# Graph-network kernel on one core: the last stage moved into the block of the edge and node stage, with its buffers

## Chip, cores and metric

The kernel runs on one core of a Trainium2 chip. The metric is the device time of one execution in microseconds; the median of three runs of the kernel before is 1783.41 us (1778.64 to 1785.8).

## What is computed

Two graph layers over 50000 nodes and 50000 edges with 128 channels in float32, each in pre-norm residual form:

```python
h = maximum(layernorm(x), 0)
ef = shifted_softplus(gaussians(edge_weight) @ Wf1 + bf1) @ Wf2 + bf2
agg = segment_sum((h @ W_lin.T)[src] * ef, dst)
x = x + shifted_softplus(agg @ Wm1 + bm1) @ Wm2 + bm2
h = maximum(layernorm(x), 0)
neigh = h[dst] @ W_neigh.T + b_neigh
agg = segment_sum(neigh, src);  count = clip(segment_sum(1, src), 1)
x = x + h @ W_self.T + b_self + agg / count
```

The edges come sorted by `dst`, so the first layer sums runs of neighbours. The second layer sums by `src`, which is not sorted.

## The kernel before

The rows are cut into 98 quads (`QUADS`) of 512. The fast path of the program has three stages, each in a `Block` of its own, in which every engine has its own list of instructions and waits on semaphores. A block ends in a barrier of all engines: each engine branches to the block's end, executes a DRAIN there and counts up a semaphore; POOL, after its own DRAIN, waits for the other four and releases them. In the trace these instructions stand under the line at which the block's `ExitStack` begins (L278, L629, L1194).

*First stage* (L278). Counts, prefix sums and ranks give the position of every edge in an order by bins of 256 source rows; its results are `start_row`, `first_row`, `pos` and `bin_row`, the first row of each bin.

*Edge and node stage* (L629). One software pipeline over the quads, written out by hand in `over_steps`: in step s each engine works on quad s of the edges and on quads up to s - 18 of later phases. POOL gathers source rows (L791, 392 indirect DMAs). SP stores messages and loads windows of them (`win`, L735), DVE makes one-hots (`hot`, L886), PE sums blocks and runs the node network, and `y` (x plus the self term) goes to `y_table` or, for later quads, stays in `y_kept`. The neighbour projection goes to `h_table`, comes back as windows (`hwin`, L758), and is multiplied with the one-hots `hotT` (L921, L1134) into `row_out`. POOL scatters these rows to `row_table` at the positions `pos` (`scatter`, L802, 392 indirect DMAs), each adding 16 to `scattered[par]`. At the end SP waits for its own stores (L780, L781), POOL for all scatters (L814), and the block ends.

*Last stage* (L1194). 98 steps, written out by hand in `over_slots`, one per quad: SP reads two bin starts from `bin_row` into registers (L248) and issues two loads of 64 x 650 elements from `row_table` into one of four row slots, `bin_rows` (L1236), and a load of `y` for five quads of eight (L1246). DVE makes `bin_rel` (L1261) and two-bin one-hots `bin_hot` of 128 x 1280, two buffers (L1264). PE sums with 20 products (L1292; each float32 product stands as two records, 40 a step). DVE makes the inverse counts (L1271, L1274), ACT scales (L1308), POOL adds `y` (L1327), ACT stores the result (L1301). The first loads of this stage must find all scattered rows in `row_table`; before, the barrier between the blocks sees to that.

The slots come free in turn: SP loads a slot again when PE has summed from it three steps before (`f_sum`), DVE rewrites a one-hot buffer when PE has read it two steps before, and ACT, POOL and the stores have four buffers each, taken over from the stage before (`x1`, `nx`, `ys`, `h1s`, `xg`, `comb1`).

Of the kernel before, what the change touches and what calls it, by code (L numbers as in the profile page):

```python
# [8 lines left out]
C = 128  # L9
P = 128  # L10
QT = 4
# [12 lines left out]
MW = C + 1  # L24
# [129 lines left out]
def gnn_kernel(nc, ins, out_dram):  # L154
# [5 lines left out]
    with ExitStack() as ctx:  # L160
# [458 lines left out]
        with nc.If(unfit == 0), ExitStack() as fast:  # L619
# [9 lines left out]
            with ExitStack() as sems:  # L629
# [55 lines left out]
                def by_half(row):  # L685

                    return row.rearrange("p (g h c) -> p h g c", g=2, h=2)
                nlnv, nroot, nsquare, nratio, nfactor, nrstd = (nsmall[:, k, :] for k in range(6))
# [3 lines left out]
                def _(sp):  # L692
# [86 lines left out]
                    for p in range(2):  # L779
                        sp.wait_ge(h1_stored[p], 16 * (QUADS // 2))  # L780
                        sp.wait_ge(y_stored[p], 16 * ((KEPT_FROM + 1 - p) // 2))  # L781

                @block.gpsimd
                def _(pool):
# [28 lines left out]
                    for p in range(2):  # L813
                        pool.wait_ge(scattered[p], 64 * (QUADS // 2))  # L814

                @block.vector
                def _(dve):
# [174 lines left out]
                    over_steps(dve, step)  # L992

                @block.scalar
                def _(act):
# [89 lines left out]
                    over_steps(act, step)  # L1085

                @block.tensor
                def _(pe):
# [101 lines left out]
                    over_steps(pe, step)  # L1190

            with ExitStack() as sems:  # L1194
                def sf(name):
                    return sems.enter_context(nc.semaphore("f_" + name))

                def sf2(name):
                    return [sf(f"{name}{p}") for p in range(2)]

                def sf4(name):
                    return [sf(f"{name}{n}") for n in range(4)]

                rows_loaded, y_loaded, stored = sf4("rows_loaded"), [sf(f"y_loaded{n}") for n in range(8)], sf4("stored")
                f_rel, f_hot, f_sum, f_cap = sf("rel"), sf("hot"), sf("sum"), sf("cap")
                f_rc, f_mean, f_out = sf("rc"), sf("mean"), sf("out")
                bin_rows = sems.enter_context(nc.sbuf_tensor("bin_rows", [P, 4, BT, RW], f32))
                bin_rel = sems.enter_context(nc.sbuf_tensor("bin_rel", [P, BT], f32))
                bin_hot = sems.enter_context(nc.sbuf_tensor("bin_hot", [P, 2, BT, BIN], f32))
                caps = sems.enter_context(nc.sbuf_tensor("caps", [P, 2, 2], f32))  # L1210
                inverse = sems.enter_context(nc.sbuf_tensor("inverse", [P, 4, 2, 2], f32))
                means, y_rows, finals = [x1, nx], [ys, h1s], [xg, comb1]
                block = sems.enter_context(nc.Block())

                def half_at(b):
                    return slice(HALF_P * b, HALF_P * b + HALF_P)

                def of_slot(pair, slot):
                    return pair[slot // 2][:, slot % 2, :, :]

                def row_of(pair, slot):
                    return of_slot(pair, slot).rearrange("p t c -> p (t c)")

                def sums_of(slot):

                    return psum[:, 2 * slot:2 * slot + 2, 0:2 * MW].rearrange("p b (h c) -> p b h c", h=2)

                @block.sync
                def _(sp):
                    def load(i, n, turn):  # L1230
                        slot, q = n % 4, quad_at(turn, n)
                        if not at_first(i, 4):
                            sp.wait_ge(f_sum, i - 3)  # L1233
                            hold(sp, sp_passed)
                        for b, start in enumerate(row_values(bin_row, 2 * q, 2, ROWS)):
                            sp.dma_start(bin_rows[half_at(b), slot, :, :].rearrange("p w c -> p (w c)"),  # L1236
                                         row_dram[bass.ds(start, BCAP), :].rearrange("(p w) c -> p (w c)", p=HALF_P)).then_inc(rows_loaded[slot], 16)

                    def load_y(i, n, turn):
                        slot, q = n % 4, quad_at(turn, n)  # L1240
                        if n in KEPT_AT:
                            return
                        if not at_first(i, 4):
                            sp.wait_ge(f_out, i - 3)
                            hold(sp, sp_passed)
                        sp.dma_start(row_of(y_rows, slot), quad_rows(y_dram, q, C)).then_inc(y_loaded[n], 16)  # L1246

                    def step(i, n, turn):
                        load(i, n, turn)
                        if not at_first(i, 1):  # L1250
                            load_y(i - 1, (n + 7) % 8, turn if n else turn - 1)
                    over_slots(sp, step)
                    load_y(QUADS - 1, (QUADS - 1) % 8, (QUADS - 1) // 8)

                @block.vector
                def _(dve):
                    def one_hots(i, n, turn):
                        slot, par, q = n % 4, n % 2, quad_at(turn, n)
                        dve.wait_ge(rows_loaded[slot], 32 * (2 * turn + n // 4) + 32)
                        wait_used(dve, f_hot, i, 1)  # L1260
                        nc.vector.tensor_scalar(bin_rel[:], bin_rows[:, slot, :, C + 1], qbin[:, bass.ds(q, 1)], None, ALU.subtract).then_inc(f_rel, 1)  # L1261
                        dve.wait_ge(f_rel, i + 1)
                        wait_used(dve, f_sum, i, 2)
                        nc.vector.tensor_tensor(bin_hot[:, par, :, :], iota4[:, 0:BIN].unsqueeze(1).broadcast_to([P, BT, BIN]),  # L1264
                                                bin_rel[:].unsqueeze(2).broadcast_to([P, BT, BIN]), ALU.is_equal).then_inc(f_hot, 1)

                    def weights_of(i, slot):

                        dve.wait_ge(f_sum, i + 1)
                        wait_used(dve, f_rc, i, 1)  # L1270
                        nc.vector.tensor_scalar(caps[:], sums_of(slot)[:, :, :, C], 1.0, None, ALU.max).then_inc(f_cap, 1)  # L1271
                        dve.wait_ge(f_cap, i + 1)
                        wait_used(dve, f_mean, i, 4)
                        nc.vector.reciprocal(inverse[:, slot, :, :], caps[:]).then_inc(f_rc, 1)  # L1274

                    def step(i, n, turn):
                        one_hots(i, n, turn)
                        if not at_first(i, 1):
                            weights_of(i - 1, (n + 3) % 4)
                    over_slots(dve, step)  # L1280
                    weights_of(QUADS - 1, (QUADS - 1) % 4)

                @block.tensor
                def _(pe):
                    def step(i, n, turn):
                        slot = n % 4
                        pe.wait_ge(f_hot, i + 1)
                        wait_used(pe, f_mean, i, 4)
                        for h in range(2):
                            for w in range(BT):  # L1290
                                for b in range(2):
                                    last = nc.tensor.matmul(bank[2 * slot + b][:, h * MW:(h + 1) * MW], bin_hot[half_at(b), slot % 2, w, h * P:(h + 1) * P],  # L1292
                                                            bin_rows[half_at(b), slot, w, 0:MW], start=(w == 0), stop=(w == BT - 1))
                        last.then_inc(f_sum, 1)
                    over_slots(pe, step)

                @block.scalar
                def _(act):
                    def store(i, slot, q):
                        act.wait_ge(f_out, i + 1)  # L1300
                        act.dma_start(tiles_of(out_dram, q, C), of_slot(finals, slot)).then_inc(stored[slot], 16)  # L1301

                    def step(i, n, turn):
                        slot = n % 4
                        act.wait_ge(f_rc, i + 1)
                        wait_used(act, f_out, i, 4)
                        for t in range(QT):
                            last = nc.scalar.activation(of_slot(means, slot)[:, t, :], sums_of(slot)[:, t // 2, t % 2, 0:C], ACT.Identity,  # L1308
                                                        scale=inverse[:, slot, t // 2, t % 2:t % 2 + 1])
                        last.then_inc(f_mean, 1)  # L1310
                        if not at_first(i, 1):
                            store(i - 1, (n + 3) % 4, quad_at(turn, n - 1))
# [880 lines left out]
```

## Time and profile before

| what | value |
|---|---|
| median of three runs | 1783.41 us |
| profiled execution | 1784.23 us, span 1780.5 us |
| edge and node stage | to 1485.8 us of the span |
| last stage | from 1493.1 to 1776.6 us |
| PE, DVE, POOL, ACT busy over the span | 88%, 81%, 62%, 61% |
| granted TensorE clock, mean | 0.949 |

The span is from the first to the last instruction; all times of the trace are counted from its start. An engine's name with a q (SPq, POOLq) is its sequencer: waits, branches, DRAINs and DMA issues, which are not counted as busy. A window row gives the stretch, its length, then busy us and instruction count (x) of PE, PEld, DVE, ACT and POOL, the granted TensorE clock, the mean busy share of the DMA engines and GB/s. A record row of a line gives the instruction, how often, its duration in ns as minimum, median and maximum, and the first and last start. In the chain of the work that ended last each piece stands with its start and duration.

### The profile page before, as it was taken

What the parts mean: (1) busy time and instruction counts of PE and PEld (TensorE: products, weight loads), DVE (VectorE), ACT (ScalarE), POOL (GpSimd) and SP (SyncE); (2) the same over time, 40 slices, a digit from 0 to 9 for tenths busy, and PEclk for the clock granted to TensorE, in tenths of its full rate; (3) what the DMA queues carried; (4) which work ended last, traced back from release to release, by engine and by line L of the source; (5) the groups of instructions that cost most, each with busy time, mean ns of one, the idle gap of its engine ahead of it and who ended that gap; (6) DMA issues with size and microseconds to landing.
All of it is one profiled execution on the core that took longest, in us unless ns stands there. A gap on an engine that the chain in (4) does not pass through costs nothing. (4 is left out here: it accounts for less than half of the span.)

```text
span 1780.5 us, 52695 instructions
## 1 busy us (share of the span) xinstructions
PE 1571.0 (88%) x14724; PEld 1209.5 (68%) x14724; DVE 1450.5 (81%) x4720; ACT 1086.9 (61%) x2615; POOL 1109.2 (62%) x938
## 2 busy tenths in 40 slices
PE   2649868999999999999999999999999854889997
PEld 1223235777777777777777777778777754888886
DVE  8998746888888888888888888888888732788886
ACT  1007767877777777777777777777775311344443
POOL 5990054446767676676666667667674363677776
PEclk9769978999999999999999999999999975999999
DMA  3000024567777777777777777776776653999997
GB/s 86 0 0 1 9 76 129 167 204 215 218 222 220 219 216 224 216 217 227 218 210 223 220 201 200 203 204 200 197 204 187 169 154 107 261 271 279 281 282 221
DMA packets 281198, 327.49 MB, mean 184 GB/s; under 512 B 42380, under 2 KB 208782, under 8 KB 281102
## 3 DMA queue, kind: packets, MB, share of 16 engines
q1 hardware_dynamic: 204270, 248.84, 48.3%
q0 software_dynamic: 25088, 51.83, 10.3%
q10 hardware_dynamic: 51744, 25.70, 5.0%
q8 instruction: 41, 0.67, 0.2%
q14 instruction: 55, 0.45, 0.1%
HBM read 206.49 MB, written 119.72 MB: 183 GB/s over the span
## 5 line engine op out<-in xcount | busy, mean ns | idle before, releaser
L791 POOL DMA_INDIRECT xg<-in_x,srcs x392 | 412.8, 1053 | 379.5 <-issue 326.2
L802 POOL DMA_INDIRECT row_table<-row_out,posq x392 | 385.6, 984 | 169.5 <-issue 114.2
L1292 PE MATMUL psum<-bin_rows,bin_hot 64*128 64x129 f32 x3920 | 248.2, 279 | 46.6 <-DVE bin_hot L1264 45.6
L1292 PEld LDWEIGHTS psum<-bin_rows,bin_hot 64*128 64x128 f32 x3920 | 230.6, 190 | 64.2 <-DVE bin_hot L1264 50.5
L1134 PE MATMUL psum<-hwin,hotT 64*128 64x128 f32 x2352 | 165.1, 289 | 16.1 <-DMA hwin<-h_table 13.7
L1134 PEld LDWEIGHTS psum<-hwin,hotT 64*128 64x128 f32 x2352 | 146.9, 195 | 29.4 <-issue 16.7
L1034 ACT ACTIVATE xn<-xg,shift,rstd 128x128 f32<-128x128 f32 x392 | 161.0, 493 | 2.7 <-DVE shift L856 2.4
L1122 PE MATMUL psum<-hot,win 64*128 64x128 f32 x2352 | 159.3, 282 | 0.7 <-DVE hot L886 0.7
L1264 DVE TENSOR_TENSOR bin_hot<-iota,bin_rel 128x1280 f32<-128x1280 f32 x98 | 146.2, 1492 | 4.3
L1122 PEld LDWEIGHTS psum<-hot,win 64*128 64x128 f32 x2352 | 140.4, 189 | 12.8 <-DVE hot L886 1.1
L1100 PEld LDWEIGHTS psum<-wneigh,nhT 128*128 128x128 f32 x784 | 96.3, 192 | 70.3 <-issue 70.0
L1113 PE MATMUL psum<-basis,wf 50*128 50x512 f32 x196 | 114.5, 665 | 26.5 <-DVE su L863 20.5
L1040 ACT ACTIVATE nhT<-psum 128x512 f32<-128x512 f32 x98 | 58.5, 597 | 125.6 <-PE psum L1106 119.3
L573 ACT ACTIVATE psum<-psum,cols 128x196 f32<-128x196 f32 x130 | 51.1, 393 | 127.9 <-PE psum L548 127.9
L1308 ACT ACTIVATE x<-psum,inverse 128x128 f32<-128x128 f32 x200 | 57.2, 368 | 108.0 <-DVE inverse L1274 108.0
L1100 PE MATMUL psum<-wf,su 128*128 128x128 f32 x784 | 117.8, 295 | 0.0
L1011 ACT ACTIVATE nclamp<-psum,cols 128x512 f32<-128x512 f32 x98 | 67.3, 687 | 77.6 <-PE psum L1156 77.4
L1100 PEld LDWEIGHTS psum<-wf,su 128*128 128x128 f32 x784 | 98.8, 198 | 23.3 <-issue 23.3
L1100 PE MATMUL psum<-wm,nsu 128*128 128x128 f32 x784 | 113.9, 288 | 0.0
L1100 PE MATMUL psum<-wneigh,nhT 128*128 128x128 f32 x784 | 113.5, 288 | 0.0
L1156 PE MATMUL psum<-aggs,wm 128*128 128x512 f32 x196 | 109.6, 641 | 3.1 <-ACT aggs L1040 3.1
L1100 PEld LDWEIGHTS psum<-wm,nsu 128*128 128x128 f32 x784 | 95.3, 192 | 22.4 <-issue 22.4
(174 smaller groups left out, 3667.7 us busy)
## 6 DMA issues: line engine op xcount, KB each, us to landing
win<-msg_table SPq DMA_DIRECT2D x392, 96.8 KB
hwin<-h_table SPq DMA_DIRECT2D x392, 96.0 KB
bin_rows<-row_table SPq DMA_DIRECT2D x196, 162.5 KB, 3.6
msg_table<-msgw SPq DMA_DIRECT2D x98, 258.0 KB
nx<-in_x_nodes SPq DMA_DIRECT2D x98, 256.0 KB
h_table<-h1s SPq DMA_DIRECT2D x98, 256.0 KB
y_table<-ys SPq DMA_DIRECT2D x61, 256.0 KB
out<-xg ACTq DMA_DIRECT2D x50, 256.0 KB, 3.8
```

The source lines that it names most:

```text
L791: nc.gpsimd.indirect_dma_start(out=xg[:, par, t, :], out_offset=None, in_=ins["x"], in_offset=bass.IndirectOffsetOnAxis(ap=srcs[:, par, t: ...
L802: nc.gpsimd.indirect_dma_start(out=row_dram, out_offset=bass.IndirectOffsetOnAxis(ap=posq[:, par, t:t + 1], axis=0), in_=row_out[:, par, t ...
L1011: nc.scalar.activation(c, ups, ACT.Relu, bias=high, scale=-1.0).then_inc(done, 1)
L1034: last = nc.scalar.activation(out[:, t, :], source[:, t, :], ACT.Relu, bias=shift_[:, t:t + 1], scale=rstd_[:, t:t + 1])
L1040: nc.scalar.activation(out, ps, func).then_inc(done, 1)
L1100: last = nc.tensor.matmul(ps[:, t * P:(t + 1) * P], left[:, t * P:(t + 1) * P], weights_[:], start=(b is None), stop=(b is None or t == QT ...
L1113: nc.tensor.matmul(u_ps[:], wf1[at:at + BASIS, :], basis[at:at + BASIS, slot, :], start=True, stop=True).then_inc(e_u, 1)
L1122: last = nc.tensor.matmul(tile_ps(agg_at, 2 * g + h), win[half_of(h), par, g, w, 0:C], hot[half_of(h), par, g, w, :], start=(w == 0), stop ...
L1134: last = nc.tensor.matmul(tile_ps(rows_at, 2 * g + h), hotT[half_of(h), par, g, w, :], hwin[half_of(h), par, g, w, :], start=(w == 0), sto ...
L1156: nc.tensor.matmul(nu_ps[:], wm1[:], aggs[:], start=True, stop=True).then_inc(n_u, 1)
L1264: nc.vector.tensor_tensor(bin_hot[:, par, :, :], iota4[:, 0:BIN].unsqueeze(1).broadcast_to([P, BT, BIN]), bin_rel[:].unsqueeze(2).broadcas ...
L1292: last = nc.tensor.matmul(bank[2 * slot + b][:, h * MW:(h + 1) * MW], bin_hot[half_at(b), slot % 2, w, h * P:(h + 1) * P], bin_rows[half_a ...
```

## The change

The block of the last stage and the `ExitStack` around it are gone. Each engine's part becomes a function, `last_sync`, `last_vector`, `last_tensor`, `last_scalar` and `last_gpsimd`, with the same loops and the same instructions, defined ahead of the edge and node stage's block and called at the end of that engine's list in it. SP gets a wait for both counts of scatters ahead of `last_sync`; POOL keeps its own. `bin_rows` and `bin_hot` no longer exist: row slots 0 and 1 lie in `win`, 2 and 3 in `hwin`, and the one-hots of even and odd steps in `hot` and `hotT`.

```diff
                 rows_loaded, y_loaded, stored = sf4("rows_loaded"), [sf(f"y_loaded{n}") for n in range(8)], sf4("stored")
...
-                bin_rows = sems.enter_context(nc.sbuf_tensor("bin_rows", [P, 4, BT, RW], f32))
-                bin_hot = sems.enter_context(nc.sbuf_tensor("bin_hot", [P, 2, BT, BIN], f32))
+                spare_rows = [t[:].rearrange("p a b w c -> p (a b w c)") for t in (win, hwin)]
+                spare_hots = [t[:].rearrange("p a b w c -> p (a b w c)")[:, 0:BT * BIN].rearrange("p (w n) -> p w n", w=BT) for t in (hot, hotT)]
+
+                def bin_rows(slot):
+                    return spare_rows[slot // 2][:, slot % 2 * BT * RW:(slot % 2 + 1) * BT * RW].rearrange("p (w c) -> p w c", w=BT)
...
-                @block.sync
-                def _(sp):
+                def last_sync(sp):
                     def load(i, n, turn):
...
-                            sp.dma_start(bin_rows[half_at(b), slot, :, :].rearrange("p w c -> p (w c)"),
+                            sp.dma_start(bin_rows(slot)[half_at(b), :, :].rearrange("p w c -> p (w c)"),
                                          row_dram[bass.ds(start, BCAP), :].rearrange("(p w) c -> p (w c)", p=HALF_P)).then_inc(rows_loaded[slot], 16)
...
@@ end of the edge and node stage, SP @@
                     for p in range(2):
                         sp.wait_ge(h1_stored[p], 16 * (QUADS // 2))
                         sp.wait_ge(y_stored[p], 16 * ((KEPT_FROM + 1 - p) // 2))
+                        sp.wait_ge(scattered[p], 64 * (QUADS // 2))
+                    last_sync(sp)
@@ POOL @@
                     for p in range(2):
                         pool.wait_ge(scattered[p], 64 * (QUADS // 2))
+                    last_gpsimd(pool)
@@ DVE, ACT, PE @@
                     over_steps(dve, step)
+                    last_vector(dve)
...
                     over_steps(act, step)
+                    last_scalar(act)
...
                     over_steps(pe, step)
+                    last_tensor(pe)
```

SP, from the last window loads of the edge and node stage to the first row loads of the last stage; the waits of an instruction stand in brackets (`a_scattered0` and `a_scattered1` count the scatters of even and odd quads). Before:

```order
978 L758 ISA
979 L758 DMA hwin<-h_table 64x384
980 L629 UNCONDITIONAL_BRANCH [waits a_h1_stored1,a_y_stored1,a_y_stored0,a_h1_stored0]
981 L1228 UNCONDITIONAL_BRANCH [waits barrier_Pool_Activation_PE_DVE_SP_release]
982 L248 TENSOR_LOAD bin_row
983 L1236 ISA
984 L1236 DMA bin_rows<-row_table 64x650
985 L1236 ISA
```

And now:

```order
978 L890 ISA
979 L890 DMA hwin<-h_table 64x384
980 L248 TENSOR_LOAD bin_row [waits a_h1_stored1,a_y_stored1,a_scattered0,a_scattered1,a_y_stored0,a_h1_stored0]
981 L730 ISA
982 L730 DMA win<-row_table 64x650
983 L730 ISA
```

Both branches, the one to the block's end and the one out of it, are gone with the barrier between them, and the register load itself carries the waits for the scatters.

POOL, from the last scatters (L802; L936 in the changed program) to the first addition of the last stage. Before:

```order
221 L802 DMA row_table<-row_out,posq 50496x130 [waits a_x_pos,a_x_rows,a_x_src]
222 L802 DMA row_table<-row_out,posq 50496x130 x3
223 L802 DMA row_table<-row_out,posq 50496x130 [waits a_x_pos,a_x_rows,a_x_src]
224 L802 DMA row_table<-row_out,posq 50496x130 x3
225 L629 UNCONDITIONAL_BRANCH [waits a_scattered1,a_scattered0]
226 L1318 UNCONDITIONAL_BRANCH [waits barrier_Pool_Activation_PE_DVE_SP_gather]
227 L1327 TENSOR_TENSOR xg<-x,ys 128x512 [waits f_y_loaded0,f_mean]
```

And now:

```order
221 L936 DMA row_table<-row_out,posq 50496x130 [waits a_x_pos,a_x_rows,a_x_src]
222 L936 DMA row_table<-row_out,posq 50496x130 x3
223 L936 DMA row_table<-row_out,posq 50496x130 [waits a_x_pos,a_x_rows,a_x_src]
224 L936 DMA row_table<-row_out,posq 50496x130 x3
225 L817 TENSOR_TENSOR xg<-x,ys 128x512 [waits f_mean,f_y_loaded0,a_scattered1,a_scattered0]
```

The two branches and the barrier are gone here too, and with them the DRAIN of POOL's block end, which this listing leaves out; the addition waits for the scatters itself. On DVE, ACT and PE the two branches go in the same way and every other instruction keeps its place.

## Rows read from the trace of the kernel before

**Rows 1.** The page, busy time of each engine.
```profile
PE 1571.0 (88%) x14724; PEld 1209.5 (68%) x14724; DVE 1450.5 (81%) x4720; ACT 1086.9 (61%) x2615; POOL 1109.2 (62%) x938
```

**Rows 2.** Windows (length, busy us and instructions, granted clock, DMA share, GB/s).
```profile
1450.00:1485.00 35.00, 14.66 (x120) 13.34 (x120) 4.65 (x14) 2.99 (x5) 24.36 (x25) 0.50 0.43 124
1485.00:1493.00 8.00, 0.00 (x0) 0.00 (x0) 0.00 (x0) 0.00 (x0) 0.00 (x0) 0.50 0.01 5
...
1500.00:1774.00 274.00, 247.37 (x3918) 229.84 (x3914) 221.87 (x389) 112.05 (x392) 196.66 (x98) 0.98 0.92 267
```

**Rows 3.** Sequencer records of line 629 (ns, first and last start).
```profile
L629 SPq DRAIN  x1: 69/69/69, 1471.1 to 1471.1; - x1
...
L629 ACTq DRAIN  x1: 627/627/627, 1476.2 to 1476.2; - x1
L629 POOLq COMPARE_BRANCH  x1: 41/41/41, 1485.8 to 1485.8; - x1
L629 POOLq DRAIN  x1: 6926/6926/6926, 1486.0 to 1486.0; - x1
L629 SPq EVENT_SEMAPHORE  x1: 17/17/17, 1493.1 to 1493.1; - x1
```

**Rows 4.** Timeline, 1474 to 1494 (start, duration, instruction, idle before it).
```profile
1473.62 2.55 PE L1134 MATMUL psum<-hwin,hotT 64*128 64x128 f32 x21
...
1483.42 0.97 POOL L802 DMA_INDIRECT row_table<-row_out,posq  x1 [0.30 <-issue]
```

**Rows 5.** Sequencer record of line 814, POOL's first wait for scatters.
```profile
L814 POOLq EVENT_SEMAPHORE  x1: 17/17/17, 1485.7 to 1485.7; - x1
```

**Rows 6.** Chain that ended last, 1490 to 1520 (start, duration).
```profile
1493.13 0.47 SPq L248
...
1494.46 2.91 DMA bin_rows<-row_table
...
1497.66 1.50 DVE bin_hot L1264
...
1499.21 7.49 PE psum L1292 x80
...
1515.87 2.53 PE psum L1292 x40
```

**Rows 7.** One-hots, row loads' landing, and the waits for them.
```profile
L1264 DVE TENSOR_TENSOR bin_hot<-iota,bin_rel x98: 1491/1492/1494, 1497.7 to 1766.9; 128x1280 f32<-128x1280 f32 x98
...
DMA to landing us min/median/max: 2.8/3.6/5.2
...
DVE bin_rel L1261 <- DMA bin_rows<-row_table: 46.6, 51, 21.6
```

**Rows 8.** Windows at the start of the last stage.
```profile
1500.00:1505.00 5.00, 5.00 (x52) 5.00 (x50) 2.03 (x5) 0.66 (x3) 0.00 (x0) 0.51 0.56 163
1505.00:1510.00 5.00, 5.00 (x90) 4.90 (x90) 3.91 (x9) 2.25 (x9) 3.06 (x2) 1.00 0.72 206
```

**Rows 9.** POOL's DRAINs at the program's start and the first stage's end.
```profile
L2183 POOLq DRAIN  x1: 173/173/173, 0.3 to 0.3; - x1
...
L278 POOLq DRAIN  x1: 688/688/688, 136.4 to 136.4; - x1
...
L791 POOL DMA_INDIRECT xg<-in_x,srcs x392 | 412.8, 1053 | 379.5 <-issue 326.2
L802 POOL DMA_INDIRECT row_table<-row_out,posq x392 | 385.6, 984 | 169.5 <-issue 114.2
```

**Rows 10.** The end: line 1194, POOL's last addition, PE's last branch.
```profile
L1194 POOLq DRAIN  x1: 1380/1380/1380, 1772.6 to 1772.6; - x1
...
L1194 ACTq DRAIN  x1: 14/14/14, 1776.4 to 1776.4; - x1
...
1772.59 1.26 POOL L1327 TENSOR_TENSOR xg<-x,y_kept 128x512 f32<-128x512 f32 x1 [1.42 <-ACT x L1308]
...
L1331 PEldq COMPARE_BRANCH  x2: 90/1913/3736, 216.4 to 1776.7; - x2
```

More of the change, by code:

```diff
@@ L687, in by_half, with sf, sf2, sf4 @@
                     return row.rearrange("p (g h c) -> p h g c", g=2, h=2)
+                def sf(name):
+                    return sems.enter_context(nc.semaphore("f_" + name))
+                def sf2(name):
+                    return [sf(f"{name}{p}") for p in range(2)]
+                def sf4(name):
+                    return [sf(f"{name}{n}") for n in range(4)]
+                rows_loaded, y_loaded, stored = sf4("rows_loaded"), [sf(f"y_loaded{n}") for n in range(8)], sf4("stored")
+                f_rel, f_hot, f_sum, f_cap = sf("rel"), sf("hot"), sf("sum"), sf("cap")
@@ new lines, in gnn_kernel @@
+                f_rc, f_mean, f_out = sf("rc"), sf("mean"), sf("out")
+                spare_rows = [t[:].rearrange("p a b w c -> p (a b w c)") for t in (win, hwin)]
+                spare_hots = [t[:].rearrange("p a b w c -> p (a b w c)")[:, 0:BT * BIN].rearrange("p (w n) -> p w n", w=BT) for t in (hot, hotT)]
+                def bin_rows(slot):
+                    return spare_rows[slot // 2][:, slot % 2 * BT * RW:(slot % 2 + 1) * BT * RW].rearrange("p (w c) -> p w c", w=BT)
+                bin_rel = sems.enter_context(nc.sbuf_tensor("bin_rel", [P, BT], f32))
@@ L1190, in _ @@
                     over_steps(pe, step)
[L1194 to L1206, printed above, removed]
-                bin_rows = sems.enter_context(nc.sbuf_tensor("bin_rows", [P, 4, BT, RW], f32))
-                bin_rel = sems.enter_context(nc.sbuf_tensor("bin_rel", [P, BT], f32))
-                bin_hot = sems.enter_context(nc.sbuf_tensor("bin_hot", [P, 2, BT, BIN], f32))
[L1210 to L1226, printed above, removed]
-                @block.sync
-                def _(sp):
[L1230 to L1235, printed above, removed]
-                            sp.dma_start(bin_rows[half_at(b), slot, :, :].rearrange("p w c -> p (w c)"),
[L1237 to L1312, printed above, removed]
-                    over_slots(act, step)
-                    store(QUADS - 1, (QUADS - 1) % 4, quad_at(QUADS // 8, QUADS % 8 - 1))
-                    for n in range(4):
-                        act.wait_ge(stored[n], 16 * (-(-(QUADS - n) // 4)))
-                @block.gpsimd
-                def _(pool):
-                    def step(i, n, turn):
-                        slot, q, keeps = n % 4, quad_at(turn, n), n in KEPT_AT
-                        pool.wait_ge(f_mean, i + 1)
-                        if not keeps:
-                            pool.wait_ge(y_loaded[n], 16 * turn + 16)
-                        if not at_first(i, 4):
-                            pool.wait_ge(stored[slot], 16 * (2 * turn + n // 4))
-                        nc.gpsimd.tensor_tensor(row_of(finals, slot), row_of(means, slot), kept_rows(q) if keeps else row_of(y_rows, slot), ALU.add).then_inc(f_out, 1)
-                    over_slots(pool, step)
```

95 lines of the change are left out of this document (added).

## The prediction

> **What bounds the kernel now.** I read the page first, then the windows, then the boundary that the change removes. The page [rows 1] shows an engine mix in which PE leads (88% of the span) and DVE follows; no single engine sets the whole. The windows cut around the change [rows 2] show where the time lies there: the end of the edge and node stage runs with PE mostly idle and at a granted clock of 0.50 (1.2 GHz), from 1485 to 1493 nothing computes at all and the DMA engines are busy for 0.01 of the time, and from 1500 to 1774 the last stage runs with DMA at 0.92 and PE at 247 of 274 us. So the last stage is full, and the gap before it is empty. Only that gap is touched.
>
> What fills the gap is seen in the sequencer records of the block's end, line 629 [rows 3]. POOL issues the last scatter at 1483.42 [rows 4]. Its semaphore wait at line 814 is over at 1485.7 [rows 5], and the branch that waits for the other parity's scatters passes at 1485.8: the rows have landed. SP had been at the barrier since 1471.1 and ACT, the last of the others, since 1476.8. Then POOL executes a DRAIN from 1486.0 for 6926 ns, and the barrier opens behind it: POOL's two semaphore instructions at 1492.9 and 1493.0, SP's at 1493.1. SP's first register load of the last stage starts at 1493.13 and the chain of work that ended last runs on from there [rows 6]. Nothing but POOL's DRAIN holds this stretch: of 7.4 us between landing and start it is 6.9.
>
> **The change part by part.**
> *SP waits for the scatters itself.* In the order of the changed program the register load of `bin_row` carries the waits for both scatter semaphores and nothing stands between it and the last window load. Before, it started at 1493.13; now it can start when POOL's branch passed, 1485.8 [rows 3]; the wait itself was over at 1485.7. Gain: 1493.13 - 1485.8 = 7.3 us. The two added waits are of the kind that costs 17 ns once the value is there [rows 5], and SP has been idle since 1471, so I cost them at nothing. Queued behind this wait on SP are only the last stage's own loads; no stage-two store or load stands behind it. Without that idle time (SP late) the two would cost some 0.04 us.
>
> *The rest of the start.* Register load 0.47, the DMA issues, landing 2.91 after the last of them, one-hots 1.50, then PE at 1499.21 [rows 6]: the same instructions, all behind SP's load, so they move by 7.3 us as a block. DVE, ACT, PE and POOL now come out of the edge and node stage with no barrier, but all of them wait for something that hangs on that load: nothing of theirs gets earlier than SP lets it.
>
> *The buffers.* Slots 0 and 1 of the bin rows are the window buffer, 2 and 3 the hidden-window buffer, and the one-hots alternate between `hot` and `hotT`. No instruction is added, and the shapes, the four row slots and the two one-hot buffers stay, so each of the last stage's 98 steps has the same work and the same waits. The edge and node stage's last readers of these four buffers are PE's products, over by 1476.2 [rows 4], long before the scatters land. Cost: nothing. From below and above: the one-hots start 98 times from 1497.7 to 1766.9, so a step is 269.2/97 = 2.8 us long; they take 1491 to 1494 ns in both old buffers alike; row loads land in 2.8 to 5.2 us [rows 7], so a spread of landings exists that another address could shift either way; I take 0, since none of the operations shows a difference between its buffers before.
>
> *The clock at the start.* PE starts the last stage at 0.50 and is granted 1.00 from about 1505 [rows 8]; the first 80 records (two steps) take 7.49 us where 40 take 2.53 at the full clock [rows 6], so the slow start costs 7.49 - 2 x 2.53 = 2.4 us. Before it PE has no work, from 1476.2 to 1499.2 or 23 us now, 16 us then. It can come up earlier or later against PE's work: between a gain of 2.4 and a loss of as much. I take 0.
>
> *The DRAIN that is removed, and the one that is left.* Here lies the choice. Are the 6.93 us work that any DRAIN has to do once POOL has issued indirect DMAs, or time that POOL needed anyway? POOL's other DRAINs [rows 9]: 173 ns at the program's start, 688 ns at the end of the first stage, 1380 ns at the kernel's end. None follows an indirect DMA since the DRAIN before it, and the last one is explained by the addition in front of it (1.26 us from 1772.59, rows 10). The long one is the only one behind indirect DMAs (392 gathers and 392 scatters), and their data had landed. In the changed kernel the block's one end, where POOL drains, comes after 98 additions, but it is the first DRAIN since those 784 DMAs. If the work hangs on the DRAIN, it stands there: behind the last addition, 1773.86 + 6.93 = 1780.79 in old times, where the last to reach the barrier was ACT at 1776.4, whose last store had to land first [rows 10]. That is some 4.3 us late, on the path that ends the kernel. Were it to start beside the addition, 1772.6 + 6.9 = 1779.5, it would be 3.1 late. Bounds: 0 (the work is done in the background or not at all) and 4.3. I take 4.3: every short DRAIN has no indirect DMA before it, and a cost of the DRAIN itself is the reading that needs nothing else.
>
> One rule speaks for the lower bound. The rows show each indirect DMA recorded for 0.97 us with 0.30 us to the next [rows 4], so 0.3 us of each is not in its record. The Trainium skill (Perfetto Trace Analysis, section "DMA Instruction — SWDGE (GPSIMD)") says that the record ends when the last descriptor is written, while the processor finishes the instruction later. By it alone the 6.93 us would be a tail that passes beside SP's loads, and the sum would be 1776.1 instead of 1780.4; no row here shows a tail of that size behind a scatter.
>
> *The end.* One block end of two goes; the one that is left has the same five engines. PE's branch of 3736 ns behind it [rows 10] sets the end of the span: 1776.7 + 3.7 = 1780.5. It stays, since its target does.
>
> **Sum**, against the profiled execution, 1784.23 us (span 1780.5 and 3.7 around it, which no part of the change touches): -7.3 + 0 + 0 + 4.3 = -3.0, so 1781.2. That execution was 0.8 above the median of the three runs shown, 1783.41; on the median it is **1780.4 us**.
>
> **The rivals.**
> 1. *The DRAIN is cheap at the end.* POOL finishes what its indirect DMAs left behind their records while the other engines go on, and the last DRAIN finds nothing: 7.3 us stay, 1783.41 - 7.3 = 1776.1. For it: 289 us pass between the last scatter and the last DRAIN. Against: the long DRAIN began when the scatters had landed, and with DMA at 0.01 in those 8 us [rows 2] there was hardly a backlog to see. The rule named above makes the same time. So does POOL paying 6.9 us before its first addition: PE starts 6.1 us after SP's load and needs 3.7 us for the first step, so that addition can't come before 1485.8 + 9.8 = 1495.6, when 1486.0 + 6.9 = 1492.9 is past.
> 2. *The clock comes up earlier on top of that*: 7.3 + 2.4 = 9.7, 1773.7. The gap in PE's work shrinks from 23 to 16 us. Against: the clock is at 0.50 from 1450 on, on thin work [rows 2], so it is low before the gap and not because of it.
> 3. *The gain is used up in the last stage.* Its DMA is at 0.92 and waits of `bin_rel` for row loads sum to 46.6 us, 21.6 of them the gap itself [rows 7]. If landings in other buffers or phases stretch a step by 0.03 to 0.075 us, nothing is left: 1783.4.
> 4. *Slower.* The same place, a larger price: 98 steps on a chain load, one-hots, PE. To end more than 0.5% above before, a step must grow by (3.0 + 8.9)/98 = 0.12 us, 4% of 2.8 us; at 0.13 us the time is 1780.4 + 12.7 = 1793. For it: the slots lie at other addresses, and the chain has no slack where a landing ends it. Against: the spread of the landings is far wider than anything seen between the buffers, and sizes and shapes are unchanged.
> The change failing to take the barrier out is not open: the order shows it gone. What could fail is that the barrier was the limit, and the rows of its records [rows 3] leave no more than 0.4 us for anything else.
>
> **How the numbers follow.** A difference under about 0.5% (8.9 us) can't be told from none in this kernel; the three runs alone span 7 us. Forecast 0.45, rival 1 0.37, rival 2 0.07, rival 3 0.07, rival 4 0.04. The forecast and rival 3 fall within 0.5% nearly wholly. Rival 1 lies 1.6 us inside the bound of 1774.5, so with the spread of runs a quarter of it falls beyond. Faster: 0.01 + 0.10 + 0.05 = 0.16; slower 0.04; same 0.80. The range takes in the forecast and rivals 1 and 3 with some 2 to 3 us of the spread of runs: 1773 to 1785.
>
> **What would show it.** In the changed profile: SP's first register load within 0.1 us of the last scatter's landing, some 7.3 us earlier against POOL's last scatter; no DRAIN there; row loads still landing in about 3.6 us and 2.8 us a step; at the end a POOL DRAIN of about 6.9 us starting behind the last addition, with ACT at the barrier some 4 us before POOL. A last DRAIN of 1.4 us makes rival 1 right. A gap over 1 us between landing and load, or a step longer by 0.05 us, makes the working wrong.

## The result, and the profile after

The changed kernel takes 1778.87 us (median of 20 runs, 1770.05 to 1787.27), the kernel before beside it 1785.95 us (20 runs, 1778.64 to 1795.25). The ratio is 0.9964 with a 95% interval of 0.9949 to 0.9979: 6.4 us less, between 3.8 and 9.1. Two later timings of the unchanged file gave 1.0000 (0.9981 to 1.0019) and 0.9971 (0.9952 to 0.9991). The first two intervals do not overlap, so one timing of a difference this small says less than its interval claims. Weighted by their intervals the three give 0.9976, or 4.3 us less, with 1.8 us either way; since they lie further apart than their intervals allow, 1.8 us is too narrow. The traces, compared below, give 2.9 us less.

All times of a trace are from its span's start. The page of the changed kernel, to be held against [rows 1]:

```profile
PE 1575.7 (89%) x14724; PEld 1213.8 (68%) x14724; DVE 1452.7 (82%) x4720; ACT 1085.4 (61%) x2615; POOL 1114.5 (63%) x938
```

Work and counts are those of before. The profiled execution took 1780.27 us, its span 1776.3. The windows around the place of the change (columns as in [rows 2]):

```profile
1450.00:1484.00 34.00, 13.65 (x114) 12.29 (x112) 4.65 (x14) 2.99 (x5) 22.80 (x23) 0.50 0.39 110
1484.00:1492.00 8.00, 1.39 (x12) 1.39 (x14) 3.02 (x4) 0.00 (x0) 0.00 (x0) 0.50 0.57 157
1492.00:1770.00 278.00, 246.70 (x3912) 229.00 (x3908) 220.66 (x389) 111.74 (x392) 200.03 (x98) 0.98 0.91 263
```

The 8 us that were empty before (DMA at 0.01) now have the DMA engines at 0.57, DVE's first one-hots and PE's first products in them. The long stretch behind them reads as it did. SP's start is seen in the chain that ended last, against [rows 6]:

```profile
1482.08 2.29 DMA row_table<-row_out,posq
...
1484.46 0.48 SPq L248
...
1485.78 3.00 DMA win<-row_table
...
1489.07 1.50 DVE hot L757
...
1490.61 9.49 PE psum L784 x120
```

The last scatter is issued at 1482.08 and SP's register load starts 2.38 us later; before, it started at 1493.13 behind a scatter at 1483.42 [rows 4, 6], 9.71 us. The gap is 7.33 us shorter. From the load to the first product are 6.15 us (6.08 before). At the end, the sequencer records of the one block end, against [rows 3, 10]:

```profile
L629 POOLq EVENT_SEMAPHORE  x2: 17/17/17, 1772.4 to 1772.5; - x2
...
L629 POOLq DRAIN  x1: 8246/8246/8246, 1764.1 to 1764.1; - x1
...
L629 ACTq DRAIN  x1: 14/14/14, 1768.0 to 1768.0; - x1
L629 SPq EVENT_SEMAPHORE  x1: 17/17/17, 1772.6 to 1772.6; - x1
```

and POOL's last addition, from the timeline of the same end:

```profile
1764.18 1.26 POOL L817 TENSOR_TENSOR xg<-x,y_kept 128x512 f32<-128x512 f32 x1 [1.30 <-ACT x L799]
```

POOL's DRAIN took 8.25 us. Before it took 1.38 us there, nearly all of it the wait for the addition [rows 10], so 6.87 us are new. ACT is at the barrier at 1767.99 and POOL releases it at 1772.53, 4.54 us later; before, those two were 0.12 us apart. So the end is 4.42 us later. The last stage in between is as long as it was, 283.53 us from SP's load to ACT's arrival against 283.28. Start and end together are -7.33 + 4.42 = -2.9 us, and the 0.25 between them is no more than executions differ by. The spans differ by 4.2 us because the edge and node stage was 1.3 us shorter in this execution (scatter at 1482.08 against 1483.42), with the same instructions in it, and PE's branch behind the barrier 0.2 us shorter (3531 ns against 3736).

One part is not in that sum: the time outside the span. Its median is 3.86 and 4.03 us in the two later timings of the changed kernel, and 4.42 and 4.30 us in the kernel before beside them. So 0.3 to 0.6 us more may be gained there; what makes this difference isn't known.

### The profile page after: what moved, and what is told of

It is laid out like the page before. It is cut to its first block and busy times, and to the rows that moved or that the text cites. A ratio compares the mean times of both kernels' runs of the same rounds, so it can differ in the third digit from the quotient of the medians.

```text
span 1776.3 us, 52683 instructions
## 1 busy us (share of the span) xinstructions
PE 1575.7 (89%) x14724; PEld 1213.8 (68%) x14724; DVE 1452.7 (82%) x4720; ACT 1085.4 (61%) x2615; POOL 1114.5 (63%) x938
## 5 line engine op out<-in xcount | busy, mean ns | idle before, releaser
L936 POOL DMA_INDIRECT row_table<-row_out,posq x392 | 386.9, 987 | 168.7 <-issue 115.0
L1029 DVE TENSOR_SCALAR comb<-x,nmv,nsmall 128x128 f32<-128x128 f32 x392 | 110.3, 356 | 0.2
L958 DVE BATCH_NORM_STATS2 stats<-xg 128x6 f32<-128x128 f32 x392 | 84.5, 278 | 29.8 <-DMA xg<-in_x,srcs 29.5
L1237 PE MATMUL psum<-wlin,hT 128*128 128x128 f32 x784 | 108.0, 282 | 0.0
```

The lines of the kernel that those rows point to most:

```text
L936: nc.gpsimd.indirect_dma_start(out=row_dram, out_offset=bass.IndirectOffsetOnAxis(ap=posq[:, par, t:t + 1], axis=0), in_=row_out[:, par, t ...
L958: last = nc.vector.bn_stats(out=stats_[:, t, :], in_=source[:, t, :])
L1029: last = nc.vector.tensor_scalar(nxn[:, t, :], x1[:, par, t, :], nmv[:, t, 0:1], nrstd[:, t:t + 1], ALU.subtract, ALU.mult)
L1237: last = nc.tensor.matmul(ps[:, t * P:(t + 1) * P], left[:, t * P:(t + 1) * P], weights_[:], start=(b is None), stop=(b is None or t == QT ...
```

## The experiments

The theory on trial: POOL's DRAIN pays for the indirect DMAs since the DRAIN before, wherever it stands, and the change only moved it from a place where all engines wait for it to one where 4.4 us of it are waited for. The main rivals: the work is done in the background, the price hides in something else at the kernel's end, or the buffers change the last stage.

**A DRAIN where POOL is idle.** After SP has left for the last stage, POOL has nothing to do until its first addition.

```diff
                         pool.wait_ge(scattered[p], 64 * (QUADS // 2))
+                    pool.drain()
                     last_gpsimd(pool)
```

> The changed kernel with one DRAIN more on POOL, behind its waits for the scatters and ahead of its first addition. Theory (the work hangs on the first DRAIN after indirect DMAs): this DRAIN takes 6.9 us beside SP's first loads and delays nothing, the one at the kernel's end falls from 8.2 to 1.4 us (it then only waits for the last addition), and the kernel ends 4.4 us earlier than the changed kernel, 7.3 earlier than the kernel before by the traces (the ratio to before should fall by 0.002 against the changed kernel's 0.996). Rival (the 8.2 us at the end are the price of any last DRAIN in this block): the last DRAIN stays at 8.2 us and the time that of the changed kernel.

Measured: 1776.42 us, ratio 0.9945 (0.9928 to 0.9963), or 9.8 us less than before. The added DRAIN and those of the block's end:

```profile
L949 POOLq DRAIN  x1: 6923/6923/6923, 1485.0 to 1485.0; - x1
```

```profile
L629 POOLq DRAIN  x1: 1375/1375/1375, 1763.4 to 1763.4; - x1
...
L629 ACTq DRAIN  x1: 14/14/14, 1767.3 to 1767.3; - x1
```

The 6.92 us stand right behind the scatters again, beside SP's loads, and the last DRAIN is back to 1.38 us, over before ACT arrives; POOL releases the others 0.13 us after ACT. One added instruction took 4.4 us off the path. The load of this execution starts 2.37 us behind the last scatter, as in the changed kernel. By its trace the gain is the whole 7.3 us, inside the interval of its timing (6.6 to 12.9). A second timing of the same file:

> e1_early_drain once more, on the chip of e10_longer_warm, as the version to hand on. Theory: the traces give -7.3 us against before, ratio 0.996; the two timings of it together lie at 0.995 to 0.997. Rival (its first 0.9945 held a gain that the traces don't show): again below 0.995.

Measured: 1780.71 us, 0.9949 (0.993 to 0.9968). The two agree.

**No DRAIN of POOL at the end**, in the changed kernel.

```diff
-                block = sems.enter_context(nc.Block())
+                block = sems.enter_context(nc.Block(no_gpsimd_drain=True))
```

> The changed kernel with POOL's DRAIN left out of the block's end; the barrier stays. Theory: the barrier gathers when ACT arrives, 4.4 us earlier than in the changed kernel, and nothing else moves: some 7.3 us below before. Rival (somebody has to wait for that work): the span falls by 4.4 us but the time around the span grows from 3.8 us to some 8, and the time stays that of the changed kernel.

Measured: 1779.26 us, 0.9966 (0.9951 to 0.9981), or 3.4 to 8.8 us less. The records of the end:

```profile
L629 POOLq EVENT_SEMAPHORE  x2: 17/17/17, 1772.8 to 1772.9; - x2
...
L629 ACTq DRAIN  x1: 14/14/14, 1772.7 to 1772.7; - x1
```

POOL releases the others 0.19 us behind ACT. What lies around the span (time less span, median over the runs) is 4.56 us, against 4.44 in the kernel before beside it, 4.02 in the changed kernel and 4.12 with the early DRAIN. So the work does not turn up behind the span in its size of some 7 us, nor in the 4.4 us that the rival wanted. The ratio alone can't tell this kernel from the changed one; the trace can.

**No DRAIN of POOL at the first block end**, in the kernel before: both blocks and the old buffers stay.

```diff
-                block = sems.enter_context(nc.Block())
+                block = sems.enter_context(nc.Block(no_gpsimd_drain=True))
```

> The kernel before with its two blocks and its own buffers, and only POOL's DRAIN left out of the first of the two block ends. Theory: the barrier itself costs no more than 0.4 us, so SP's first register load starts within 0.5 us of POOL's branch, and the last DRAIN of the kernel takes 8.2 us: the time is that of the changed kernel, some 2.6 us below before. Rival (the block boundary costs as such, by branches and semaphores): the load still starts several us behind the branch and the time is that of before.

Measured: 1782.75 us, 0.9987 (0.997 to 1.0004), or 2.3 us less, with an interval that takes in no change. The traces decide. The barrier between the stages, the start behind it and the kernel's end:

```profile
L629 POOLq EVENT_SEMAPHORE  x2: 17/17/17, 1485.1 to 1485.2; - x2
...
L629 POOLq COMPARE_BRANCH  x1: 41/41/41, 1485.0 to 1485.0; - x1
```

```profile
1485.33 0.48 SPq L248
```

```profile
L1194 POOLq DRAIN  x1: 8248/8248/8248, 1765.2 to 1765.2; - x1
...
L1194 ACTq DRAIN  x1: 14/14/14, 1769.1 to 1769.1; - x1
```

The barrier itself opens 0.3 us behind POOL's branch; SP's load stands 2.76 us behind the last scatter (9.71 before, 2.38 changed). And the 8.25 us DRAIN appears at the end, with no block merged and no buffer moved. So one DRAIN moved accounts for 6.95 of the 7.33 us at the start and for all of the 4.4 at the end; the rest of the barrier is worth 0.4 us. This block end is not wholly the old one without a DRAIN: each engine has two semaphore instructions in it where it had one, 17 to 51 ns each.

**The buffers alone**: the two blocks of the kernel before, with row slots and one-hots in `win`, `hwin`, `hot` and `hotT`, which are allocated so that they outlive the first of the two blocks.

```diff
-                win = st("win", [P, 2, 2, WT, MW])
+                win = fast.enter_context(nc.sbuf_tensor("win", [P, 2, 2, WT, MW], f32))
...
-                bin_rows = sems.enter_context(nc.sbuf_tensor("bin_rows", [P, 4, BT, RW], f32))
+                spare_rows = [t[:].rearrange("p a b w c -> p (a b w c)") for t in (win, hwin)]
...
-                bin_hot = sems.enter_context(nc.sbuf_tensor("bin_hot", [P, 2, BT, BIN], f32))
```

> The kernel before with its two blocks, its barrier and its DRAINs, and only the row slots and one-hots laid into the edge and node stage's buffers, at the addresses that they have in the changed kernel. Theory (the buffers do nothing): ratio 1.000 within the interval, row loads land in 3.6 us, a step is 2.8 us, the DRAIN at the boundary 6.9 us. Rival (the part of the measured 7 us that the DRAIN's move doesn't explain, 3 to 4 us, comes from the buffers): ratio 0.998 and a last stage that is 3 us shorter.

Measured: 1787.9 us, 1.0002 (0.9981 to 1.0024). Nothing, within 4 us. The start is that of before:

```profile
L629 POOLq DRAIN  x1: 6926/6926/6926, 1491.7 to 1491.7; - x1
```

The load stands 9.80 us behind the scatter. The last stage of this profiled execution was 287.0 us long against 283.3, but from the first product to ACT's arrival that stage spans 275 to 283 us over executions of nearly the same kernels (281.0 here), so one trace can't carry a difference of 4 us in it. The rival asked for a last stage 3 us shorter and a ratio of 0.998; the trace shows nothing of it, and 0.998 lies just outside the interval.

**The changed kernel again**, on two more chips, since the first ratio and the traces stood 3.5 us apart.

> The changed kernel once more, to narrow what is left open: its traces account for -7.3 + 4.4 = -2.9 us and its first timing gave -6.4 (2.7 us either way). Theory (the rest is the spread of the runs): the ratio to before lies nearer 0.998 and the next kernel's drain-free sisters lie 4.4 us below it. Rival (another gain of 3 to 4 us that the traces of one execution don't show): 0.9964 again.

Measured: 1782.56 us, before 1783.57, ratio 1.0000 (0.9981 to 1.0019). The ratio is no quotient of the two medians.

> The changed kernel a third time, beside e13_longer_warm_again on one chip. Theory (traces: -7.3 at the start of the last stage, +4.4 at its end): ratio to before 0.998, and the mean over the three timings there too. Rival: 0.9964 as the first time.

Measured: 1780.95 us, 0.9971 (0.9952 to 0.9991). In both the last DRAIN was 8246 ns again. What follows for the size is told with the result.

**What a DRAIN costs.** If it is a fixed price after any number of indirect DMAs, a DRAIN behind a few costs as much as one behind 784. DRAINs were put ahead of the scatters of six steps, and two behind the last wait for scatters.

```diff
+DRAIN_AT = (73, 98, 99, 101, 107, 115)
...
+                        if isinstance(s, int) and s in DRAIN_AT:
+                            pool.drain()
                         if there(s - 18):
                             scatter(s - 18, even)
...
+                    pool.drain()
+                    pool.drain()
                     last_gpsimd(pool)
```

> The changed kernel with plain DRAINs on POOL: ahead of its scatters in steps 73, 98, 99, 101, 107 and 115 of the edge and node stage, and two in a row behind the last scatter's landing. Read from it is how long a DRAIN takes after how many indirect DMAs (about 508, 260, 4, 8, 24, 32, then 4, then 0). Theory (a fixed price of the first DRAIN after any number of indirect DMAs): 6.9 us each, plus at most 2.4 us where a DMA is still under way, the second of the two in a row under 0.1 us, the last of the kernel 1.4. Rival (a price per DMA): the DRAINs after 4, 8, 24 and 32 take under 1 us and only the two long stretches cost 2 us and more. The time is longer than the changed kernel's by what the DRAINs hold up, and is not read.

Measured: 1783.53 us in one run. The two DRAINs behind the landed scatters:

```profile
L952 POOLq DRAIN  x1: 371/371/371, 1491.5 to 1491.5; - x1
```

```profile
L953 POOLq DRAIN  x1: 46/46/46, 1491.9 to 1491.9; - x1
```

Four landed DMAs since the DRAIN before cost 0.37 us, none 0.05 us. The price is not fixed, and the expectation of 6.9 us each fell. The other six started while DMAs were under way, so only their time beyond the last landing (taken from the trace's semaphore counts) says something; here is the sixth, with 32 DMAs since the fifth:

```profile
L946 POOLq DRAIN  x1: 6515/6515/6515, 1477.8 to 1477.8; - x1
```

It ended at 1484.35, the last landing before that was at 1483.01, so 1.35 us. In the second kernel of this kind only the places differ:

```diff
-DRAIN_AT = (73, 98, 99, 101, 107, 115)
+DRAIN_AT = (2, 4, 8, 16, 99, 115)
```

> As e5_drain_counts, with POOL's DRAINs ahead of the scatters in steps 2, 4, 8, 16, 99 and 115, so after 12, 8, 16, 32 gathers, then some 650 DMAs, then 64 scatters, then 4, then 0. In e5_drain_counts a DRAIN went on past the last landing for 0.2 us after 4 DMAs, 0.36 after 8, 1.0 after 24, 1.35 after 32, 4.9 after 196 and 6.2 after 516. Theory (some 42 ns for each indirect DMA since the last DRAIN, up to a ceiling): 0.3 to 0.7 us after 8 to 16 gathers, 1.3 after 32, 2.7 after 64 scatters, 6 to 7 after 650. Rival (it is the time that has passed, or the scatters alone, and not the count): the gathers cost nothing, or the 64 scatters no more than 32 did.

Measured: 1781.28 us in one run. Its fifth and sixth DRAIN:

```profile
L946 POOLq DRAIN  x1: 6335/6335/6335, 1340.3 to 1340.3; - x1
```

```profile
L946 POOLq DRAIN  x1: 10917/10917/10917, 1469.0 to 1469.0; - x1
```

All of both kernels, in order of the indirect DMAs issued since the DRAIN before. The counts follow from the program's loops; the two longest in the first kernel are 516 and 196, not the 508 and 260 of its expectation.

| DMAs since the last DRAIN | time beyond the last landing, us |
|---|---|
| 0 (landed) | took 0.05 |
| 4 (landed, twice) | took 0.37, 0.38 |
| 4 | 0.20 |
| 8 | 0.36, 0.37 |
| 12 | 0.54 |
| 16 | 0.69 |
| 24 | 1.02 |
| 32 | 1.34, 1.35 |
| 64 | 3.96 |
| 196 | 4.92 |
| 516 | 6.16 |
| 648 | 1.03 |
| 784 (before, landed) | took 6.93 |

Up to 32 the time beyond the last landing is some 42 ns for each DMA, gathers (e9_more_counts) and scatters alike. Above, it isn't a function of the count: 64 show nearly four times what 648 do, where 2.7 us and 6 to 7 us were expected. The measure leaves out what a DRAIN does before the last landing, and it does something there: 4 DMAs show 0.20 us beyond it, but cost 0.37 us when all had landed. The DRAIN after 648 ran for 5.3 us before its last landing and may have done most of its work in them. That can't explain the 64, whose DRAIN had 7.0 us before its last landing and took 3.96 more. What else fills or empties this backlog, these runs don't tell.

**PE's slow start.** The clock was the prediction's second unknown. Two kernels keep PE at work between its last product of the edge and node stage and its first of the last stage, with products whose sums nobody reads; both have the early DRAIN as well, and SP loads its first registers and issues its first three loads of `y` ahead of its wait for the scatters (the loop has four quads, and the `y` of one of them is kept on the chip).

```diff
+WARM = 8
...
+                    first_starts = row_values(bin_row, 2 * quad_at(0, 0), 2, ROWS)
+                    for n in range(4):
+                        load_y(n, n, 0)
+                    for p in range(2):
+                        sp.wait_ge(scattered[p], 64 * (QUADS // 2))
                     over_slots(sp, step)
...
                     over_steps(pe, step)
+                    pe.wait_ge(n_hn, QUADS)
+                    for k in range(WARM):
+                        nc.tensor.matmul(bank[7][:], wm1[:], aggs[:], start=True, stop=True)
                     last_tensor(pe)
```

> The changed kernel with three additions: POOL's DRAIN behind its scatter waits (as in e1_early_drain), SP's first register load and first three loads of y ahead of its scatter waits, and 8 products of 128 x 512 on PE behind the edge and node stage, whose sums nobody reads. Theory: the DRAIN gives 4.4 us, the register load 0.5, and PE, busy until about its first sums, starts the last stage at the full clock, where the slow start cost 2.4 us: together 7.3 us less than the changed kernel, 1.5 to 3 us less than e1_early_drain. Rival 1: the clock stays at 0.50 over the 8 products, which then take 17 us instead of 12 and delay the last stage's start by 3 us. Rival 2: the loads of y take the DMA engines from the first row loads, which land 0.5 us later, and the register load gives nothing.

Measured: 1775.34 us, 0.995 (0.9923 to 0.9977), no better than the early DRAIN alone. The timeline of PE and the windows say why:

```profile
1481.70 7.54 PE L1336 MATMUL psum<-aggs,wm 128*128 128x512 f32 x16
1497.94 2.31 PE L790 MATMUL psum<-win,hot 64*128 64x129 f32 x18 [8.69 <-DVE hot L763]
```

```profile
1485.00:1490.00 5.00, 4.24 (x10) 1.52 (x8) 0.00 (x0) 0.00 (x0) 3.78 (x5) 1.00 0.16 53
1490.00:1495.00 5.00, 0.00 (x0) 0.00 (x0) 0.00 (x0) 0.00 (x0) 0.82 (x1) 0.78 0.29 81
1495.00:1500.00 5.00, 2.06 (x18) 2.06 (x20) 3.44 (x4) 0.00 (x0) 0.00 (x0) 0.50 0.69 183
```

The products brought the clock to 1.00 (2.4 GHz), but ended 8.7 us before the first one-hots were there, and by then it was at 0.50 (1.2 GHz) again. They took 7.5 us, not the 12 expected of them. The first one-hots start 6.53 us behind the last scatter, against 6.96 with the early DRAIN alone, so the earlier register load gave about its 0.5 us and the loads of `y` took nothing of it. The products were then made to last:

```diff
-WARM = 8
+WARM = 17
```

> e8_start_and_drain with 17 products in place of 8. There they were over at 1489.3, the clock was granted in full from about 1483, PE was idle for 8.7 us, and its first step was again 4.7 us long at 0.50. Theory (PE must be busy until its first sums): 17 products of 0.86 us end within a microsecond or two of the one-hots, the first two steps take 2.5 us each instead of 4.7 and 2.7, and the last stage is 2.4 us shorter than in e1_early_drain. Rival (the start is not what the last stage waits for, DMA is): the first steps are short, but the stage from the first row load to the last store lasts as long as before, 282 to 284 us.

Measured: 1777.27 us beside 1787.79 before, 0.9933 (0.991 to 0.9956), or 12.0 us less. The chain that ended last and two windows:

```profile
1480.64 15.34 PE psum L1336 x34
1496.01 7.16 PE psum L790 x120
```

```profile
1490.00:1495.00 5.00, 5.00 (x13) 2.13 (x13) 0.77 (x2) 0.00 (x0) 0.00 (x0) 1.00 0.46 130
1495.00:1500.00 5.00, 4.97 (x73) 4.14 (x73) 4.05 (x7) 1.03 (x4) 0.00 (x0) 1.00 0.50 136
```

The first three steps take 7.16 us at the full clock, where the kernel with the early DRAIN alone took 8.68 and the changed one 9.49:

```profile
1491.13 8.68 PE psum L784 x120
```

Without the added products this time differs from execution to execution: 8.54 us in e3_before_no_drain, 9.85 in e11_early_drain_again. The third step ends 15.2 us behind the last scatter, against 17.2, 18.0 and, before the change, 25.5. Of the 2.0 us between this kernel and the early DRAIN alone, 1.5 are the clock, and 0.5 are the earlier register load: the first one-hots start 6.46 us behind the scatter against 6.96.

That these 2.0 us reach the kernel's end is not shown, so the rival, that the last stage's DMA hides them, stays open. From the last scatter to ACT's arrival at the barrier are 282.8 and 284.0 us in the two traces with 17 products, 284.7 and 291.4 us in those of the early DRAIN alone, and 283.5, 285.9 and 288.1 us in the three of the changed kernel.

> e10_longer_warm once more. Theory: 7.3 us for the barrier's DRAIN, taken out of the end too, 0.5 for the register load and 2.2 for the first two steps make 10 us or 0.9944 against before, 7 us below the changed kernel; its first timing gave 0.9933. Rival (the start is hidden by the last stage's DMA): some 0.996, as e1_early_drain.

Measured: 1777.14 us, 0.9942 (0.9924 to 0.996). Its two ratios are the lowest of the study, and both of its timings are better than before. Whether it beats the early DRAIN alone (0.9945, 0.9949) is not shown: the timings can't tell, and the 2 us of the traces are seen in the first three steps only.

## Why the prediction was right

The range held the time, and the forecast of 1780.4 us lies 1.5 us above the measured median. That the two stand so close is in part luck: the forecast started from 1783.41 us, a median of three runs, and over 20 runs the kernel before takes 1785.95, so a start 2.5 us too low made up for part of a difference of 6.4 us where 3.0 were forecast. Nor does the time decide between the forecast and rival 1: 1778.9 lies about midway between 1780.4 and 1776.1. What decides is the last DRAIN in the trace. Step by step:

- *SP waits for the scatters itself, -7.3.* Measured -7.33. The signs named were there: the load stands 0.09 us behind the last landing, no DRAIN is left at that place, and what follows moved as a block. The kernel with only that DRAIN taken out shows 6.95 of it.
- *The DRAIN that is left, +4.3.* Measured +4.42, with a DRAIN of 8.25 us beside and behind the last addition. This was the choice the forecast hung on, and it held by the mechanism it named: two other kernels removed this DRAIN or paid it early, and in both POOL released the others within 0.2 us of ACT's arrival. The two later traces of the changed kernel show 4.5 us there again.
- *The reason given for it* was less than right. "Every short DRAIN has no indirect DMA before it" leaves open whether the price is one sum or a sum for each DMA. The counts show some 42 ns for each up to 32 beyond the last landing and no rule above. For this change it made no difference, since the same 784 DMAs stand before the DRAIN in both kernels.
- *Rival 1, the DRAIN cheap at the end, 1776.1.* It fell. 280 us without an indirect DMA went by and the work was still there, 6.87 us of it. Its argument, that POOL finishes behind the records, is the one for which the prediction named the Trainium skill (Perfetto Trace Analysis, section "DMA Instruction — SWDGE (GPSIMD)"): the record ends when the last descriptor is written. Nothing here speaks against that; but the 6.9 us are no such tail. They are run by the DRAIN, whenever it comes. The Trainium skill also says (VectorE: DVE Perf Modes, section "The DRAIN you can't avoid") that the DRAINs which the runtime puts ahead of and behind a kernel take a constant 12 ns or so on all five engines. The DRAINs of this trace are those of the program's own block ends, so they neither confirm nor contradict it: ACT's took 14 ns, POOL's 8246 ns.
- *Rival 2, the clock.* Right to leave it out: the changed kernel starts at 0.50 again, with its first product at 1490.61, and the mean is at 0.92 in the window from 1495 on; so its first three steps took 9.49 us against 9.75.

```profile
1490.00:1495.00 5.00, 4.39 (x40) 4.39 (x42) 2.28 (x3) 0.00 (x0) 0.00 (x0) 0.50 0.76 212
1495.00:1500.00 5.00, 5.00 (x84) 4.88 (x80) 4.01 (x8) 2.28 (x8) 1.85 (x2) 0.92 0.52 137
```

The price, put at 2.4 us for two steps, was 2.3 for three here (9.49 less 7.16) and 1.4 to 2.7 over the other executions (8.54 to 9.85), so this term is good to about 1 us in one execution. Only products that lasted until the first one-hots brought all of it back. The 3.7 us that the prediction has for the first step are half of two steps; by the records the first alone took 4.7 us, at 0.50. The bound for POOL's first addition, worked out with it, only gets safer by that.

- *The buffers, 0, and rivals 3 and 4.* The kernel with the buffers alone gives 1.0002 (0.9981 to 1.0024), and the last stage of the changed one is 0.25 us longer. Row loads land in 3.6 us in the median, as before, and a step is 2.8 us. Nothing of 0.03 us a step is seen, though the timing could hide 4 us. One one-hot in each buffer took 2.4 to 2.6 us where all were alike before [rows 7], as the maxima show:

```profile
L757 DVE TENSOR_TENSOR hot<-iota,bin_rel x49: 1491/1492/2593, 1489.1 to 1755.8; 128x1280 f32<-128x1280 f32 x49
L757 DVE TENSOR_TENSOR hotT<-iota,bin_rel x49: 1491/1493/2435, 1490.9 to 1758.5; 128x1280 f32<-128x1280 f32 x49
```

That is 1 us here and there and not the new addresses: with the first barrier's DRAIN taken out and the old buffers kept, five of the 98 took 2.35 to 2.60 us.

```profile
L1264 DVE TENSOR_TENSOR bin_hot<-iota,bin_rel x98: 1491/1492/2603, 1489.8 to 1759.5; 128x1280 f32<-128x1280 f32 x98
```

The sum of the prediction was -3.0 us; the traces give -2.9 (start and end) and the weighted timings -4.3, with at least 1.8 either way. The prediction also took the time outside the span to be touched by no part of the change; there 0.3 to 0.6 us less were measured.

## What to carry to other kernels

A barrier's price can be one engine's DRAIN, and here merging blocks did not remove it but moved it to the next block end: look for who waits at the new place. After many indirect DMAs give POOL its DRAIN where it is idle and nobody waits for it; here one added instruction turned 3 us of gain into 7 by the traces. And the products that were only there for TensorE's clock brought it back when they lasted until the real ones started, and not when they ended 8.7 us earlier.

## What the runs showed of the hardware beyond what was expected

- A DRAIN on POOL behind indirect DMAs has work of its own that does not go away by waiting: 6.93 us when the scatters had just landed, and 6.87 us 280 us later. A second DRAIN right behind another takes 46 ns.
- Beyond the last landing a DRAIN goes on for about 42 ns for each DMA since the DRAIN before, from 8 (0.36 us) to 32 (1.35 us), but for 1.03 us after 648 and 3.96 us after 64. This stays open.
- TensorE's granted clock rose from 0.50 to 1.00 under 128x512 float32 products that nobody reads and was back at 0.50 when PE took up work after 8.7 us without any; with 17 products, up to the first sums, it stayed at 1.00.
- The time of one kernel spreads over 17 us from run to run (1770.05 to 1787.27), and the ratio of the same two kernels came out as 0.9964, 1.0000 and 0.9971 in three timings.
